# Rests between GpSimd's row scatters, and the last four sums as additions

### Which function is being tuned?

```python
tki = jax.lax.top_k(masked, TOPK)[1]              # 8 of 32 experts for each token
tkw = jnp.take_along_axis(scores, tki, axis=1)
tkw = tkw / (tkw.sum(-1, keepdims=True) + 1e-20) * SCALE
combine = (jax.nn.one_hot(tki, E) * tkw[..., None]).sum(1)
g = silu(einsum('th,eih->tei', h, w_gate)); u = einsum('th,eih->tei', h, w_up)
routed = einsum('tei,ehi->th', g * u * combine[:, :, None], w_down)
x = x + routed + shared                           # the sum over a token's 8 experts
```

### What was edited?

A helper `rest` is added on GpSimd: one power operation on 8 columns, into a buffer of its own that nobody reads, and a wait for its end. It stands ahead of two of the second block's steps and ahead of every fourth step of the last two blocks, ten in all. A step is two row scatters. In the tail, the reduction over eight results becomes three additions (the first in two instructions), written in place.

```diff
+        resting = sb("resting", [P, 2 * TQ])
...
-        last_sum = ybuf[YBUFS - 2:YBUFS]
...
+            gp.memset(resting[:, TQ:], 1.0).then_inc(pool_seq, 1)
+            gp.wait_ge(pool_seq, seq.add())
...
+            def rest():
+
+                gp.tensor_tensor(resting[:, 0:TQ], resting[:, TQ:], minus_half[:, 0:TQ], ALU.pow).then_inc(pool_seq, 1)
+                gp.wait_ge(pool_seq, seq.add())
...
             dispatch(1, 7)
+            rest()
             dispatch(1, 8)
...
             dispatch(1, 11)
+            rest()
             dispatch(1, 12)
...
             for k in range(2 * Q * TOPK):
                 i, step = Q + k // (2 * TOPK), k % (2 * TOPK)
+                if k % 4 == 0:
+                    rest()
                 dispatch(i, step)
                 for _ in range(0 if k < 12 else 1):
                     scatter(n)
                     n += 1
...
-                step(ve.reduce_sum(last_sum[g % 2], y.rearrange("p k d -> p d k"), AX.X))
-                step(ve.tensor_tensor(xs[:, g, :], xs[:, g, :], last_sum[g % 2], ALU.add))
+                add_half(y, 0).then_inc(dve_seq, 1)
+                seq.add()
+                step(add_half(y, 1))
+                step(add_quarters(y))
+                step(add_last(y))
+                step(add_to_token(g, y))
```

### Where does the old version spend its time?

How to read it: one execution, slowest core, us unless ns; L and a number is a source line. 1 busy time by engine, 2 the same in 40 slices (tenths; PEclk the granted TensorE clock), 3 DMA queues, 4 the chain that set the end, 5 groups by cost and what they waited for, 6 DMA issues and landing times.

```text
span 729.0 us, 11575 instructions
## 1 busy us (share of the span) xinstructions
PE 604.0 (83%) x2693; PEld 439.3 (60%) x2693; DVE 416.6 (57%) x1575; ACT 363.6 (50%) x988; POOL 365.5 (50%) x414
## 2 busy tenths in 40 slices
PE   4999899999987998940096665679999999999995
PEld 3666476557753755610074444468878878888774
DVE  7876558946898597410244121134445444478798
ACT  3767688758675742300002222245655656676660
POOL 4233125505426778777303666645555555565530
PEclk9999999999999899765589766779999999999998
DMA  8996000000001346334304655556655556699964
GB/s 292 400 392 224 0 2 0 1 0 1 1 0 72 109 152 245 117 140 166 126 9 142 216 174 178 185 182 204 182 168 179 182 173 186 194 395 393 369 257 156
DMA packets 62063, 119.69 MB, mean 164 GB/s; under 512 B 8667, under 2 KB 45583, under 8 KB 59951
## 3 DMA queue, kind: packets, MB, share of 16 engines
q1 hardware_dynamic: 47935, 76.84, 31.6%
q0 software_dynamic: 13488, 41.04, 15.1%
q10 hardware_dynamic: 576, 1.08, 0.4%
HBM read 61.29 MB, written 57.64 MB: 163 GB/s over the span
## 4 chain that ended last, share of the span: by engine, by line
PE 58%; DVE 13%; issue 10%; ACT 6%; another core or an unknown queue 5%; POOL 5%; DMA 1%; SPq 0%; ACTq 0%; DVEq 0%; POOLq 0%
PE ps L2039 19%; PE ps L2059 10%; PE ps L1677 5%; PE ps L1890 5%; PE ps L1662 4%; POOL xrows L608 4%; PE ps L1701 3%; PE ps L2052 3%; PE ps L1688 2%; DVE tokrow L748 2%; PE ps L1648 2%; ACT hat L1401 2%; ACT hat L1393 2%; PE ps L1797 1%
## 5 line engine op out<-in xcount | busy, mean ns | idle before, releaser
L2039 PE MATMUL ps<-arena,mats 128*128 x636 | 172.4, 395 | 14.0 <-ACT mats L1452 11.5
L608 POOL DMA_INDIRECT xrows<-tokrow,place_of x128 | 129.4, 1011 | 44.4 <-issue 37.2
L1273 DVE TENSOR_TENSOR mats<-ps,mats 128x128 f32<-128x128 f32 x159 | 46.2, 291 | 161.0 <-ACT mats L1459 125.2
L2039 PEld LDWEIGHTS ps<-arena,mats 128*128 128x128 f32 x636 | 112.9, 198 | 26.9 <-issue 17.2
L2059 PE MATMUL ps<-arena,mats 128*128 x318 | 102.0, 404 | 5.3 <-issue 3.6
L1459 ACT ACTIVATE mats<-ps 128x128 f32<-128x128 f32 x159 | 44.3, 279 | 86.7 <-PE ps L2039 38.6
L703 POOL DMA_INDIRECT yrows<-hatT,mats x48 | 46.0, 959 | 73.7 <-ACT hatT L1476 62.6
L1452 ACT COPY mats<-ps 128x256 f32<-128x256 f32 x159 | 58.3, 367 | 18.9 <-PE ps L1890 17.2
L2059 PEld LDWEIGHTS ps<-arena,mats 128*128 128x128 f32 x318 | 50.4, 200 | 21.1 <-issue 10.3
L2052 PE MATMUL ps<-ident,mats 128*128 128x128 f32 x159 | 45.5, 286 | 21.1 <-issue 13.7
L544 POOL TENSOR_SCALAR var_eps<-variance 128x4 f32<-128x4 f32 x24 | 5.2, 219 | 104.0 <-ACT hat L1393 103.5
(11 more groups left out here) (243 smaller groups left out, 1164.1 us busy)
## 6 DMA issues: line engine op xcount, KB each, us to landing
hat<-xrows SPq DMA_DIRECT2D x81, 160.0 KB
rows<-xrows SPq DMA_DIRECT2D x78, 160.0 KB
arena<-in_experts SPq DMA_DIRECT2D x4, 1920.0 KB
xrows<-padrow SPq DMA_DIRECT2D x32, 160.0 KB
hat<-yrows SPq DMA_DIRECT2D x5, 1024.0 KB
tokrow<-yrows SPq DMA_DIRECT2D x5, 1024.0 KB
hatT<-yrows SPq DMA_DIRECT2D x5, 1024.0 KB
xrows<-padrow SPq DMA_DIRECT2D x1, 4960.0 KB
```

What stands on the lines that cost most here:

```text
L608: gp.indirect_dma_start(out=xrows[:, :], out_offset=bass.IndirectOffsetOnAxis(ap=place_of[:, g, k:k + 1], axis=0), in_=tokrow[:, g, :], in ...
L2039: mm = te.matmul(bank(6 + u)[:, 0:2 * I], turned_row[u][:, dc * P:(dc + 1) * P], arena[:, dc * D:(E - 1) * WCOL + (dc + 1) * D][:, bass.ds ...
```

### What were the times without the change?

| | |
|---|---|
| time, median of 3 runs | 728.26 us (724.97 to 728.82) |
| the profiled execution | 730.28 us, span 729.0 us |
| TensorE busy | 604.0 us, 83% |
| VectorE busy | 416.6 us, 57% |
| ScalarE busy | 363.6 us, 50% |
| GpSimd busy | 365.5 us, 50% |
| row scatters (GpSimd, L608) | 128, 129.4 us busy |

### Faster or slower?

The kernel now needs 3.1% less time.

The changed kernel took 705.67 us (median of 10 runs, 700.74 to 708.84), the kernel before in the same comparison 727.94 us: a ratio of 0.9693 (95% interval 0.9660 to 0.9726), some 22 us faster. The forecast was 675 us, between 645 and 700 us: the direction was right, the gain was less than half of the 53 us forecast. The profiled execution has a span of 704.3 us, against 729.0 us.

The account below looks back on a forecast made before the run. It took VectorE's stall during GpSimd's unbroken scatters to sit on the path, GpSimd's own rate to hold the mixed stretch, and VectorE the tail: 40 + 8 + 5 = 53 us, from 728 to 675 us, between 645 and 700 us.

Parts of the forecast that it names:

- free most of the 33.1 us and the smaller stalls behind it, about 40 us: 300 to 364 us, 44 unbroken row scatters: ten rests free about 40 us; row tiles begin near 350, not 388 us.
- The named wait: VectorE's 33.1 us wait between 300 and 364 us, taken to sit on the path and to be mostly freed.
- the earlier stretch: Before 300 us: a 1.04 us power operation follows every six to eight scatters, and no such long stall appears.
- The mixed stretch: Where row and result scatters mix: a rest only after twelve transfers, where GpSimd already pauses 2.93 us; gain 5 to 10 us.
- GpSimd's own rate: Mixed stretch: said to hold the rest, twelve transfers and a rest 16.3 us, against 17.7 us from pause to pause.
- The tail: Last four sums on VectorE: three additions, 2.41 us, replace each 3.69 us reduction; about 4.7 us gained if reads land in time.
- The strongest way to the other side: Scatter stretches: stalls follow amount written, rests cost 11 us, only tail's 4.7 us return: 734 us; slower by over 0.5%: 0.05.

### Why was the prediction wrong in size and right in direction?

**The main cause of the gain.** Ten short pauses among GpSimd's indirect scatters took 22 us off 728 us together with cheaper last sums. The sums alone gave 0.64% (ratio 0.9936), 4.7 us; the other 18 us are the pauses. While GpSimd issued indirect scatters one every 1.27 us, the other engines came nearly to a stop: from 312 to 345 us VectorE did nothing, and TensorE was busy for 6.8 of the 30 us from 315 us. With a pause of a 1.04 us power operation after every eight scatters, the first row tile started at 368.61 us and not at 389.15 us. A pause of 0.12 us in the same places gave no more than the sums alone (ratio 0.9917): the break alone does nothing.

**The step that failed: ten pauses "free most of the 33.1 us and the smaller stalls behind it, about 40 us", so that the row tiles begin near 350 us.** The named wait did vanish, but others of 10.6 and 12.4 us came up further on, and the row tiles began 20.5 us earlier, not 40. The prediction took the earlier stretch, where a power operation stands after six to eight scatters, as proof that such a break cures the stall. It didn't work out the pace there. Just before the stall six scatters with their small operations took 8.86 us (285.79 to 294.65 us), 1.48 us each; the change makes it only 1.40 us. The dose was read from the kind of instruction and not from the time between scatters.

**The wait that was priced was a link, not the stall itself.** The prediction counted 33.1 us in which VectorE waits for nothing that the profile shows. In the kernel, this operation of VectorE waits for ScalarE's sigmoid of the expert scores, and in the timeline of the kernel before it starts 0.03 us behind its end (start us, us, idle time before it in brackets):

```profile
345.24 0.28 ACT L1439 ACTIVATE mats<-ps 128x128 f32<-128x128 f32 x1 [39.74 <-issue]
...
345.55 0.29 DVE L854 TENSOR_TENSOR mats<-mats,gbias 128x128 f32<-128x128 f32 x1 [33.11 <-issue]
```

TensorE had ended ScalarE's input at 306.38 us, so it was ScalarE that stood for 39 us with its input ready. "issue" says only that no releaser is on record. The stall went on behind that wait, until all engines ran freely from 362 us, 7 us behind the last scatter of the unbroken row (355.11 us). From there ordinary work took the 27 us to the first row tile.

**What stands in its place: the pace.** With the mean time per scatter in the unmixed stretch set by rests alone, the first row tile started like this:

| time per scatter, us | how | first row tile, us | ratio |
|---|---|---|---|
| 1.27 | no rests, additions only | 390.70 | 0.9936 |
| 1.28 | 0.12 us after eight | 390.68 | 0.9917 |
| 1.40 | 1.04 us after eight (the change) | 368.61 | 0.9693 |
| 1.40 | the same, without the five later pauses | 372.64 | 0.9722 |
| 1.54 | 2 x 1.04 us after eight | 345.53 | 0.9594 |
| 1.55 | 1.04 us after four | 337.07 | 0.9542 |

So the reasoning was right that pauses ease the stall and that the stall lay on the path; with twice as many pauses the first tile came 52 us earlier than before, at 337 us, where the prediction had promised 350 us for half as many. The rows order the runs by pace, but they also order them by the number of power operations, and no run made a long pause of another instruction. Against the kind of instruction speaks a stretch of the run with 20 pauses, behind its last row scatter, where result scatters stand 1.63 us apart with no power operation between them and the tiles go at 6 in 10 us:

```profile
476.16 0.96 POOL L713 DMA_INDIRECT yrows<-routing,mats  x1 [0.67 <-DVE mats L1277]
477.79 0.96 POOL L713 DMA_INDIRECT yrows<-routing,mats  x1 [0.67 <-ACT routing L1492]
```

There the tiles set the pace of the scatters, so this shows that 1.63 us does no harm, not that time alone cures.

**What piles up is not on record, but it isn't the scatters' data.** That something piles up while GpSimd is too fast and drains when it isn't fits all rows of the table. From 315 to 330 us of the kernel before, in the midst of the stall, GpSimd issued 12 row scatters of 128 rows of 1,280 bytes, 1.97 MB in all, and the queue that carries them (packets, MB, share of the 16 DMA engines) moved just that:

```profile
q0 software_dynamic: 576, 1.97, 36.6%
...
xrows<-tokrow,place_of POOLq DMA_INDIRECT x12
```

From 357 to 362 us, with the stall still on, that queue moved nothing; the only queue at work was the one of SyncE's DMAs:

```profile
q1 hardware_dynamic: 108, 0.12, 6.6%
```

**The mixed stretch: forecast 5 to 10 us, measured none.** The first 31 tiles took 103.4 us before and 104.4 us after. It was right that a rest after twelve transfers changes little there, as GpSimd already stopped at such places to wait for a tile. The reason given, GpSimd's own rate, was not what held the tiles: with a pause after every three transfers GpSimd was slower (1.64 us each, 446.61 to 451.54 us for three), and the tiles went at 5 to 6 in 10 us where they had gone at 2. The stretch is held by the same stall.

**The tail: forecast 4.7 us, measured 4.7 us** between the traces and 4.7 us (2.3 to 7.0) with the additions alone. Each reduction of 3.69 us became 1.28, 0.69 and 0.42 us. The reads from memory landed in time.

**The strongest way to the other side, that the stall follows the amount written and not the unbroken row, fell:** the same 128 row scatters cost far less once they were spread.

**Why a freed stretch pays less than it frees.** With pauses for every mixed step the tiles ran ahead, and GpSimd then worked off 44 result scatters in a row, from 460.41 to 515.95 us. In the 50 us from 450 us TensorE was busy for 11.46 us. A stall that comes from GpSimd's pace moves to wherever GpSimd has work waiting, so that this run, with 30 pauses, ended no better (0.9565) than the one with 20 (0.9542).

**What held the engines.** ScalarE stood 39.7 us beside GpSimd's scatters before the change. The Trainium skill, SBUF — State Buffer, section Who interferes with whom, says that TensorE and ScalarE never wait on anyone at the memory's engine ports. By that rule the stall is no port wait; the trace doesn't show the ports, so it can't confirm this, and what held ScalarE lies outside that section's table.

The Trainium skill, Perfetto Trace Analysis, section DMA Instruction — SWDGE (GPSIMD), says that what the profiler shows of such a transfer ends when its descriptors are written, not when the data have moved. That fits the trace, where the slice is 0.96 us whether the others run or stand; it also means that the slice can't show whether the data keep up, and the queue's own rows above had to.

### What carries over to other kernels?

Where GpSimd issues indirect scatters back to back, look at the other engines from some microseconds on: instructions far apart, "issue" and "remote" as what ended their waits, is the sign. Space the scatters by time, in many small pauses, until the others run; here 1.40 us per scatter brought the first row tile 20.5 us earlier, and 1.55 us in small pauses 52 us. Then look where GpSimd's backlog went, because a later unbroken run of scatters brings the stall back.

### What did the runs show of the hardware that was not expected?

- The stall held even SyncE, whose register moves touch no tile. The six moves ahead of its first row reads in the stall of the kernel before (ns min/median/max, first and last start in us), and 42 of the same moves later in the kernel:

```profile
L484 SPq MOVE hat<-xrows x6: 691/700/709, 325.6 to 349.4; - x6
...
L484 SPq MOVE hat<-xrows x42: 29/29/100, 500.8 to 628.7; - x42
```

- The same mark stands where the run with a pause for every mixed step worked off its 44 result scatters, which ties that stretch to the same stall:

```profile
L483 SPq MOVE hat<-xrows x7: 12/700/1394, 461.8 to 509.3; - x7
```

- A stalled TensorE ran one by one through matmuls, each a weight load and 512 columns, that had run together a little earlier. Timeline of TensorE, kernel before; at 309.54 us four such matmuls of the same line had taken 1.88 us together:

```profile
324.22 1.01 PE L1786 MATMUL ps<-hatT,shared 128*128 128x512 f32 x1 [1.09 <-issue]
327.02 1.01 PE L1786 MATMUL ps<-hatT,shared 128*128 128x512 f32 x1 [1.78 <-issue]
```

- So it is the instructions or their signals that come late, not the data. Whether these are fetched, handed on or signalled late stays open; no run here separates them. Every timed run has a span and a granted clock on record, so none tells whether the stall would be there if the chip recorded nothing.
- TensorE's clock was low in the stall and behind it: from 330 to 350 us, with TensorE busy for 0.83 us, the granted clock was 0.50, the lower of its two levels (1.2 GHz), and from 388 to 492 us it was 0.75 on average, while in the mixed stretch with a pause for every step it was 1.00. How much of the time is the clock's was not measured.
- A short instruction of GpSimd and a wait for its end cost next to nothing: eight scatters and a 0.12 us memset took 10.22 us (313.17 to 323.39 us), eight unbroken ones in the kernel before 10.11 us (312.43 to 322.54 us).
